# A convolution-and-experts block: a layer norm centred by another engine, small loads from another queue, and 64x64 products on four quadrants

### What does this kernel compute?

```python
a = pair_repr @ Wa + ba
b = pair_repr @ Wb + bb
g = jax.nn.sigmoid(pair_repr @ Wg + bg)
ab = jnp.einsum('bijk,bikl->bijl', a, b)
return g * ab @ Wo + bo
...
m = jnp.mean(v, axis=1, keepdims=True)
s = jnp.var(v, axis=1, keepdims=True)
return (v - m) / jnp.sqrt(s + eps)
...
x = x + _L0_conv_ref(_ln_c(x), ...)
t = _to_tokens(x)
t = t + _L0_ffn_ref(_ln_t(t), router_w, w1, w2, w3)
```

### Which lines change?

The diff has three parts that do not depend on each other, and what follows from them.

*Small loads.* The eleven loads of biases, router weights and the row of `bb` go from SP's list to the head of ACT's list.

*First layer norm.* DVE now only sums over the channels and turns the sum into a negated mean (`negated_means`); POOL adds it to the group (`centre`, which POOL already did in the second layer norm). POOL's memset of `w2_all` comes after these four. Of each half of the image, DVE copies image 0 and ACT image 1 into `x_pairs`; ACT's second copy stands behind its first two groups of `xt`. The four weight copies of ACT come one after each square.

*Products.* `Wa`, `Wg` and `Wb` are held as 64x64 weights, once for each image. For odd channels the product with `Wa` of image 0 is written to the upper half of the partitions and that of image 1 to the lower half, so that the four products of a group stand in all four quadrants; `a` is kept with even and odd channels apart (`a_par`). `Wb` and the products of `a` and `b` go by 16 channels with even and odd ones in turn in the two pairs of quadrants and in two PSUM banks; the last product swaps odd channels back. `Wg` stays on the two diagonal quadrants. `a_and_gate` and `b_of_channels` take turns group by group.

```diff
@@ -124,6 +124,7 @@
         a_mat = sb("a_mat", [P, H, C])
         x_pairs = a_mat[:, :, :].rearrange("p a b -> p (a b)").rearrange(
             "p (h b w) -> p h b w", h=HH, b=B)
+        a_par = a_mat[:, :, :].rearrange("p a b -> p (a b)").rearrange("p (i h c) -> p i h c", i=2, h=H)
         x1 = a_mat
         g_mat = sb("g_mat", [P, H, C])
         ln2 = g_mat
...
@@ -324,17 +326,6 @@
             sp.wait_ge(s_stz, 2)
             load_stage(0)
 
-            sp.wait_ge(s_zero, 4)
...
-            sp.dma_start(bb_row[:, :], bb.partition_broadcast(P)).then_inc(s_wc, 16)
             load_w2(0)
...
@@ -414,19 +405,24 @@
             g.affine_select(out=before[:, :], in_=before[:, :], compare_op=ALU.is_gt, fill=0.0, base=0,
                             pattern=[[1, P]], channel_multiplier=-1).then_inc(s_const, 1)
 
-            pool.wait_ge(s_zero, 4)
+            pool.wait_ge(s_zero, 2)
             for b in range(B):
                 s = slice(b * W, (b + 1) * W)
-                for dst, src in ((wa_s[s, :], Wa), (wg_d[s, s], Wg), (wb_s[s, :], Wb), (wo_d[s, s], Wo)):
+                for dst, src in ((wa_s[s, :], Wa), (wg_s[s, :], Wg), (wb_s[s, :], Wb), (wo_d[s, s], Wo)):
                     pool.dma_start(dst, src).then_inc(s_wp, 16)
 
             g.memset(zeros[:, :], 0.0).then_inc(m_tz, 1)
+
+            def centre(src, dst, gr, base):
+                pool.wait_ge(s_mean, base + gr + 1)
+                g.tensor_tensor(group(dst, gr), group(src, gr), per_row_group(1, gr).unsqueeze(2).to_broadcast([P, GH, C]),
+                                ALU.add).then_inc(s_cen, 1)
+
+            for gr in range(LN_GROUPS):
+                centre(xt, ln1, gr, 0)
             g.memset(w2_all[:, :, :, :], 0.0).then_inc(s_const, 1)
-
             for gr in range(LN_GROUPS):
-                pool.wait_ge(s_mean, gr + 1)
-                g.tensor_tensor(group(ln2, gr), group(x1, gr), per_row_group(1, gr).unsqueeze(2).to_broadcast([P, GH, C]),
-                                ALU.add).then_inc(s_cen, 1)
+                centre(x1, ln2, gr, LN_GROUPS)
 
             pool.wait_ge(s_x1st, 16)
             g.tensor_copy(count_lo, iota_bf[:, 0:LO_A].unsqueeze(2).to_broadcast([P, LO_A, HK_BATCH])).then_inc(s_cu, 1)
@@ -465,9 +461,25 @@
         def _(act):
             a = nc.scalar
 
-            for g in range(LN_GROUPS):
-                act.wait_ge(s_xt, g + 1)
-                a.copy(group(xt, g).rearrange("p h c -> p (h c)"), bank2(g)).then_inc(s_xc, 1)
+            act.wait_ge(s_zero, 2)
+            for b in range(B):
+                s = slice(b * W, (b + 1) * W)
+                for i, src in ((1, bg), (2, bo)):
+                    act.dma_start(bias[s, i:i + 1], src.unsqueeze(1)).then_inc(s_wc, 16)
+
+                for half in range(2):
+                    act.dma_start(bias[b * W + half:(b + 1) * W:2, 0:1],
+                                  ba[half * HH:(half + 1) * HH].unsqueeze(1)).then_inc(s_wc, 16)
+                act.dma_start(rw_d[s, b * E:(b + 1) * E], router_w.rearrange("e c -> c e")).then_inc(s_wc, 16)
+            act.dma_start(bb_row[:, :], bb.partition_broadcast(P)).then_inc(s_wc, 16)
+
+            for q in range(2):
+                act.wait_ge(s_x[q], 32)
+                hs = slice(q * HH // 2, (q + 1) * HH // 2)
+                a.copy(x_pairs[:, hs, 1, :], x_in[:, 1, hs, :]).then_inc(s_xpa, 1)
+                for g in (2 * q, 2 * q + 1):
+                    act.wait_ge(s_xt, g + 1)
+                    a.copy(group(xt, g).rearrange("p h c -> p (h c)"), bank2(g)).then_inc(s_xc, 1)
 
             def w13_copies(experts):
                 for e in experts:
             act.wait_ge(s_var, LN_GROUPS)
             a.activation(per_row(3), per_row(2), ACT.Sqrt, bias=eps[:, 0:1], scale=1.0 / C).then_inc(s_std, 1)
             a.activation(table[:, :], eps[:, 0:1], ACT.Sigmoid)
             act.wait_ge(s_wc, N_BIAS * 16)
-            for n in range(8):
-                act.wait_ge(s_ag, 2 * n + 1)
-                a.activation(span(a_mat, n), ps[:, n % 2, :], ACT.Identity, bias=bias[:, 0:1]).then_inc(s_aev, 1)
-                act.wait_ge(s_ag, 2 * n + 2)
-                a.activation(span(g_mat, n), ps[:, 2 + n % 2, :], ACT.Sigmoid, bias=bias[:, 1:2]).then_inc(s_gev, 1)
+            for u in range(LN_GROUPS):
+                act.wait_ge(s_ag, 2 * u + 1)
+                for odd in range(2):
+                    a.activation(group(a_par[:, odd, :, :], u).rearrange("p h c -> p (h c)"), ps[:, odd, :],
+                                 ACT.Identity, bias=bias[:, 0:1]).then_inc(s_aev, 1)
+                act.wait_ge(s_ag, 2 * u + 2)
+                for i in range(2):
+                    a.activation(span(g_mat, 2 * u + i), ps[:, 2 + i, :], ACT.Sigmoid, bias=bias[:, 1:2]).then_inc(s_gev, 1)
             w13_copies(range(SE, E))
             act.wait_ge(s_const, 8)
...
@@ -590,11 +605,9 @@
             v.memset(eps[:, 0:1], EPS_CONV)
             note(v.memset(eps[:, 1:2], EPS_FFN))
 
-            def centre(src, dst, g, ready):
-                ready()
+            def negated_means(src, g):
                 link(v.reduce_sum(per_row_group(0, g), group(src, g), axis=AX_X))
-                v.scalar_tensor_tensor(group(dst, g), per_row_group(0, g).unsqueeze(2).to_broadcast([P, GH, C]),
-                                       -1.0 / C, group(src, g), ALU.mult, ALU.add).then_inc(s_cen, 1)
+                v.tensor_scalar(per_row_group(1, g), per_row_group(0, g), -1.0 / C, None, ALU.mult).then_inc(s_mean, 1)
 
             def variance(g, base):
                 dve.wait_ge(s_sq, base + g + 1)
@@ -621,20 +634,18 @@
             for q in range(2):
                 dve.wait_ge(s_x[q], 32)
                 hs = slice(q * HH // 2, (q + 1) * HH // 2)
-                v.tensor_copy(x_pairs[:, hs, :, :].rearrange("p h b w -> p b h w"), x_in[:, :, hs, :]).then_inc(s_xp, 1)
+                v.tensor_copy(x_pairs[:, hs, 0, :], x_in[:, 0, hs, :]).then_inc(s_xp, 1)
 
             for g in range(LN_GROUPS):
-                centre(xt, ln1, g, lambda: dve.wait_ge(s_xc, g + 1))
+                dve.wait_ge(s_xc, g + 1)
+                negated_means(xt, g)
                 if g >= 1:
                     variance(g - 1, 0)
             variance(LN_GROUPS - 1, 0)
 
             dve.wait_ge(s_wc, N_BIAS * 16)
             dve.wait_ge(s_wp, N_MATRIX * 16)
-            for b in range(B):
-                s = slice(b * W, (b + 1) * W)
-                ins = v.tensor_copy(wa_d[s, s].rearrange("p (h a) -> p a h", a=2), wa_s[s, :].rearrange("p (a h) -> p a h", a=2))
-            ins.then_inc(s_wa, 1)
+            v.tensor_copy(wa_p[:, :].rearrange("p (h a) -> p a h", a=2), wa_s[:, :].rearrange("p (a h) -> p a h", a=2)).then_inc(s_wa, 1)
             dve.wait_ge(s_rwc, 1)
             v.tensor_copy(rw_c[:, :], ps[:, 4, 0:2 * E]).then_inc(s_rwk, 1)
             dve.wait_ge(s_std, 1)
@@ -644,17 +655,20 @@
                                 per_row_group(3, g).unsqueeze(2).to_broadcast([P, GH, C]),
                                 ALU.mult).then_inc(s_ln1, 1)
 
-            for q in range(8):
-                dve.wait_ge(s_bp, q + 1)
-                v.tensor_tensor(b_mat[:, 8 * q:8 * q + 8, :], ps[:, 4 + q % 4, :].rearrange("p (c l) -> p c l", c=8),
-                                bb_row[:, :].unsqueeze(1).to_broadcast([P, 8, W]), ALU.add).then_inc(s_bev, 1)
+            for u in range(4):
+                dve.wait_ge(s_bp, u + 1)
+                for odd in range(2):
+                    v.tensor_tensor(b_mat[:, 16 * u + odd:16 * (u + 1):2, :], ps[:, 4 + 2 * (u % 2) + odd, :].rearrange("p (c l) -> p c l", c=8),
+                                    bb_row[:, :].unsqueeze(1).to_broadcast([P, 8, W]), ALU.add).then_inc(s_bev, 1)
 
             dve.wait_ge(s_gev, 8)
-            for q in range(8):
-                dve.wait_ge(s_ab, q + 1)
-                v.tensor_tensor(gated[:, :, 8 * q:8 * q + 8].rearrange("p h c -> p c h"),
-                                ps[:, q % 4, :].rearrange("p (c h) -> p c h", c=8),
-                                g_mat[:, :, 8 * q:8 * q + 8].rearrange("p h c -> p c h"), ALU.mult).then_inc(s_gd, 1)
+            for u in range(4):
+                dve.wait_ge(s_ab, u + 1)
+                for odd in range(2):
+                    own = slice(16 * u + odd, 16 * (u + 1), 2)
+                    v.tensor_tensor(gated[:, :, own].rearrange("p h c -> p c h"),
+                                    ps[:, 2 * (u % 2) + odd, :].rearrange("p (c h) -> p c h", c=8),
+                                    g_mat[:, :, own].rearrange("p h c -> p c h"), ALU.mult).then_inc(s_gd, 1)
 
             for g in range(LN_GROUPS):
                 for n in (2 * g, 2 * g + 1):
@@ -960,35 +974,50 @@
             pe.wait_ge(s_rwk, 3)
             t_.matmul(ps[:, 4, 0:2 * E], centre_c[:, :], rw_d[:, :], start=True, stop=True).then_inc(s_rwc, 1)
 
-            def a_and_gate(ns):
-                for n in ns:
-                    if n % 2 == 0:
```

(89 more changed lines are left out.)

33 lines of the change are left out of this document (13 added, 20 removed).

### Where does the old version spend its time?

The page is one execution under the profiler, slowest core; times in us unless marked ns, Lnnn a source line. Parts: engine busy times, 40 slices in busy tenths (PEclk is TensorE's granted clock), DMA queues, the critical chain, the costliest instruction groups (busy, mean ns, idle before and its releaser), DMA issues.

```text
span 550.2 us, 11400 instructions
## 1 busy us (share of the span) xinstructions
PE 438.9 (80%) x3772; PEld 330.6 (60%) x3772; DVE 350.0 (64%) x807; ACT 224.5 (41%) x487; POOL 299.3 (54%) x317
## 2 busy tenths in 40 slices
PE   0649999910739999999999999898898898888514
PEld 0527786800627777777777776666665676666313
DVE  3862247898974667777777777566566666666335
ACT  0753321669003444444444444444443444434201
POOL 7000002300037777777777777777777777777710
PEclk9959989755767999999999999999999999999955
DMA  8450010301525544554454454444444444458167
GB/s 185 98 124 1 2 53 1 154 25 81 243 71 184 185 168 157 177 169 164 166 170 168 167 171 168 166 132 160 167 130 164 147 150 166 161 135 248 53 239 226
DMA packets 47370, 78.35 MB, mean 142 GB/s; under 512 B 21040, under 2 KB 30256, under 8 KB 46960
## 3 DMA queue, kind: packets, MB, share of 16 engines
q1 hardware_dynamic: 38000, 63.33, 32.7%
q0 software_dynamic: 9344, 14.69, 11.5%
HBM read 22.81 MB, written 13.30 MB: 66 GB/s over the span
## 4 chain that ended last, share of the span: by engine, by line
PE 44%; POOL 25%; DVE 10%; issue 10%; DMA 5%; ACT 5%; SPq 0%; POOLq 0%; DVEq 0%; ACTq 0%
PE ps L1092 16%; POOL y_rows_of_picks L446 13%; POOL loop_mem L440 11%; PE ps L1105 9%; ACT arena L528 3%; PE ps L1071 3%; PE ps L983 3%; PE ps L1006 3%; DMA loop_mem<-token_rows,gather_idx 2%; PE ps L1095 2%; PE ps L970 2%; PE ps L971 1%; PE ps L1077 1%; DMA arena<-x_dram 1%; DVE g_mat L756 1%
## 5 line engine op out<-in xcount | busy, mean ns | idle before, releaser
L440 POOL DMA_INDIRECT loop_mem<-token_rows,gather_idx x142 | 139.6, 983 | 90.2 <-DVE gather_idx L795 47.2
L1092 PE MATMUL ps<-x_tile,w_ring 64*128 64x256 f32 x1420 | 174.7, 390 | 0.0
L446 POOL DMA_INDIRECT y_rows_of_picks<-loop_mem,scatter_idx x142 | 140.4, 989 | 43.3 <-issue 40.8
L827 DVE TENSOR_TENSOR a_mat<-loop_mem,ps 128x512 f32<-128x512 f32 x142 | 97.7, 688 | 97.8 <-ACT loop_mem L543 91.0
L1092 PEld LDWEIGHTS ps<-x_tile,w_ring 64*128 64x128 f32 x1420 | 132.8, 189 | 40.3 <-issue 27.2
L543 ACT ACTIVATE loop_mem<-ps 128x512 f32<-128x512 f32 x142 | 84.8, 597 | 98.3 <-PE ps L1092 98.3
L1105 PE MATMUL ps<-a_mat,w_ring 128*64 128x256 f32 x852 | 107.6, 388 | 0.0
L553 ACT COPY y_both<-ps 128x256 f32<-128x256 f32 x71 | 26.4, 372 | 119.3 <-PE ps L1105 119.3
L1105 PEld LDWEIGHTS ps<-a_mat,w_ring 128*64 128x64 f32 x852 | 54.8, 136 | 32.4 <-issue 11.0
L428 POOL TENSOR_TENSOR g_mat<-a_mat,stat 128x1024 f32<-128x1024 f32 x4 | 7.6, 1902 | 87.3 <-DVE stat L666 87.3
L1071 PE MATMUL ps<-ident,loop_mem 128*128 128x128 f32 x142 | 31.1, 302 | 26.5 <-DMA loop_mem<-token_rows,gather_idx 26.4
(11 more groups left out here) (168 smaller groups left out, 465.0 us busy)
## 6 DMA issues: line engine op xcount, KB each, us to landing
w_ring<-w_all SPq DMA_DIRECT2D x71, 384.0 KB
w_ring<-w_all SPq DMA_DIRECT2D x71, 192.0 KB
token_rows<-arena SPq DMA_DIRECT2D x1, 4352.0 KB, 11.8
loop_mem<-L_ffn_w_dram SPq DMA_DIRECT2D x16, 160.0 KB
loop_mem<-token_rows,gather_idx POOLq DMA_INDIRECT x142
y_rows_of_picks<-loop_mem,scatter_idx POOLq DMA_INDIRECT x142
arena<-x_dram SPq DMA_DIRECT2D x4, 512.0 KB, 8.3
x_rows<-a_mat SPq DMA_DIRECT2D x1, 2048.0 KB, 7.8
```

Of the source, the lines that this page charges most:

```text
L440: g.indirect_dma_start(x_rows[j][:, q, :], None, rows_dram, bass.IndirectOffsetOnAxis(ap=gather_idx[:, t, q:q + 1], axis=0)).then_inc(m_x[ ...
L446: g.indirect_dma_start(y_dram, bass.IndirectOffsetOnAxis(ap=scatter_idx[:, t, q:q + 1], axis=0), y_rows[j][:, q * C:(q + 1) * C], None).th ...
L827: v.tensor_tensor(h, silu_buf[p], ps[:, 2 * p + 1, :], ALU.mult).then_inc(m_hd, 1)
L1092: ins = t_.matmul(ps[:, bank, c % 2 * TILE:(c % 2 + 1) * TILE], w13_ring[j % RING][k, c * P:(c + 1) * P], x_tile[j % RING][k, :], start=Tr ...
```

### What were the times without the change?

| what | value |
|---|---|
| median of three runs | 552.22 us |
| the profiled execution's own time | 552.29 us |
| its span on the core | 550.2 us |
| PE busy | 438.9 us (80%) |
| DVE busy | 350.0 us (64%) |
| POOL busy | 299.3 us (54%) |
| ACT busy | 224.5 us (41%) |
| chain that ended last, by engine | PE 44%, POOL 25%, DVE 10%, issue 10% |

### What happened to the run time?

The kernel now needs 1.7% less time.

The full change takes 543.65 us (runs of 541.26, 543.46 and 543.84) against 551.98 for the kernel before in the same session: 0.983 of its time, 95% interval 0.981 to 0.986. A second series gave 543.49 (five runs, 540.91 to 543.9), ratio 0.9833, interval 0.9811 to 0.9855. A ninth run took 657.24 us with a mean granted clock of 0.639, where the others have 0.902 to 0.907; it ran in a slower state and is left out of the median. The forecast was 540 with a range of 537.5 to 555: faster as forecast, but 3.65 us above the forecast time. Six of the eight runs lie between 543.1 and 543.9 and two near 541; the first profile is of a run near 541, so a second one, of a run of 543.49, is read beside it.

The account below looks back on a forecast made before the run. Nothing bounds the whole span; up to 88.28 us, a load-and-centre chain bounds stage 1 and PE stages 2 and 3. +2.1 - 9.9 - 4.65 = -12.4 us on 552.29 gives 540; range 537.5 to 555.

Parts of the forecast that it names:

- The quadrants: Products of `Wa`, `Wb` and `a` by `b`: four quadrants side by side, narrow passes near 28 ns instead of 57; chance 0.52.
- no gain: Rival for products on quadrants sharing rows: they take turns, pace stays near 57 ns, +4.5 us, 556.8; chance 0.16.
- only `Wa`: Rival: only the `Wa` products gain, their operand being read nearly in sequence; +1.0 us, 553.3; chance 0.14.
- one narrow set: Rival: only `Wb` or only the `a` by `b` products gain, or both gain half; about 546.5 us; chance 0.18.
- Stage 2: First scaled group to the end of the `Wa`, `Wg` and `Wb` products: 20.7 us instead of 30.57, 9.9 less.
- the `Wb` passes: Narrow products in stage 2: 64 passes at half of 3.63 us, 1.82.
- Exactly a half: Price of four quadrants, taken as half the former time; possible range from half to no gain, nearest rows being column halves.
- Stage 3: Products of `a` and `b` up to the output products: DVE's copies end last, 12.1 us instead of 16.72, 4.65 less.
- Stage 1: Loading and centring up to the first scaling: 2.1 us later; bounds 3 us earlier to 5 us later.
- The late second copy on ScalarE: Image copy in stage 1, behind two evacuations: PE resumes at 18.3, fourth evacuation ends at 23.1 instead of 20.17, 2.9 later.
- The issues on ScalarE: Small loads at the start of stage 1: priced as on SP, 7.08 us, ending at 9.9; PE starts at 12.4.
- The chain from there to the last variance: Squares, sums, means and centring after the fourth evacuation in stage 1: 10.8 us instead of 11.64, 0.8 gained.

Follow-up runs that it names:

- `parts_ab`: Kernel before with only the small loads, image copies, first centring and weight copies changed, every product as before; 555.34 us against 551.81.

### Why was the prediction right and where it missed?

**The quadrants: right.** Products on quadrants that share rows run side by side; narrow passes went from 55 to 30 and 34 ns where 28 was forecast. The rivals "no gain", "only `Wa`" and "one narrow set" are out: both sets gained, and a group's `a` products take 0.90 us in the chain at the full clock, where 0.86 was forecast. The long runs of narrow `Wb` passes account for some 6 of the 8.0 us that stage 2 gained; how the rest divides between `Wa` and the new order of the products no run separates.

**Stage 2: the term of the `Wb` passes was too small.** 22.55 us were measured in both profiles, 20.7 forecast. Up to the first long run of `Wb` passes, at 43.82 in the first profile, the forecast is off by 0.2 us (8.5 instead of 8.3). The rest is those passes, whose three long runs took 2.02, 2.01 and 4.46 us (43.82 to 45.84, 48.57 to 50.58, 53.32 to 57.78) where 1.82, 1.82 and 3.64 were forecast, 1.2 us together, and `a` with gate at 2.73 instead of 2.58, twice. "Exactly a half" came from the column halves of the earlier trace rows, whose operands are not read at a step; a bound on both sides, with the half as the lower one, would have been the honest use of that row.

**Stage 3: right.** 12.06 and 12.14 us against 12.1, with DVE ending last, two copies to a piece. "TensorEngine Tiling (Array Packing)" of the Trainium skill (PSUM Bottleneck) says that with a faster TensorE the copy out of PSUM may become the bottleneck; DVE's copies back to back from 66.09 us agree.

**Stage 1: the mechanism right, the sizes missed.** The late second copy on ScalarE is shown by the 2.14 us that PE waits for it, and the fourth evacuation ended at 23.02 in the second profile where 23.1 was forecast. The issues on ScalarE took 7.73 us in the first profile, from 2.85 to 10.58, and 7.38 in the second, and not 7.08, which put PE's start at 13.09 and 12.75 instead of 12.4. The chain from there to the last variance took 10.32 us instead of 10.8. So the first scaling came 1.4 us later in the second profile and 0.3 in the first, instead of 2.1. What was missed is that the transposes' pace is itself uncertain by 1.5 us from one execution to the next. In time the loss is larger than forecast: 3.5 us in `parts_ab`, of which a trace shows 1.4 ahead of the first scaling; where the rest lies stays open.

**The output products: the step that wasn't there.** The sum ended where the output products start: -12.4 against -12.39 measured in the first profile, which agrees only because a smaller loss in stage 1 and a smaller gain in stage 2 cancel (+0.3 - 8.0 - 4.66). In the second it is -11.2. Behind that point nothing was counted, and 1.4 to 2.95 us are lost there. The sentence that DVE ends last in stage 3 already says that PE will wait, and the earlier trace rows show what PE's clock does after a stretch with little to do; the two were not put together. For the run of 543.49: +1.4 - 8.0 - 4.6 + 2.95 = -8.25, and the gathers start 8.23 us earlier.

### What carries over to other kernels?

When a change makes TensorE wait for another engine, look at the products that come next: their clock is part of the price, unless their pace is set by reading a stepping operand. Here it cost wide products 1.4 to 2.95 us in the traces. Before more of the array is used for small products, look at the step of their operands; sequential reading on two quadrants (29.4 ns) was worth as much as four quadrants with a step (30.0 to 34.3), and both together gave 14.9. And when copies are shared out to an engine that evacuates for the same reader, count when it comes to them: 0.5 us saved on DVE's copy cost 3.6 us.

### What did the runs show of the chip that was not expected?

Two executions of one kernel had the same 16 transposes at 1.94 and 3.44 us. The granted clock reads 1.00 around them in both profiles, so that column does not tell them apart. The ratio of the two times, 1.77, is near that of the two levels of the clock, 2.4 and 1.2 GHz; that the level differed is an inference from the pace alone. "TensorE: Matmul & The Clock Gate" of the Trainium skill (Part 1) says that the number of products that run cold differs between runs of the same kernel, and these two profiles, read by their pace, agree.

Narrow products on a free quadrant overtake earlier ones. In the full change four `Wb` passes start ahead of the last two gate passes, which stand before them in PE's list. The gate products use the two diagonal quadrants, and the first odd channel's `Wb` products, four passes, the other two; the trace does not name the quadrant (PE's timeline):

```profile
42.06 1.50 PE L995 MATMUL ps<-arena,wg_s 64*64 64x512 f32 x6
42.98 0.44 PE L1008 MATMUL ps<-wb_s,arena 64*64 64x64 f32 x4
43.40 0.60 PE L995 MATMUL ps<-arena,wg_s 64*64 64x512 f32 x2
43.82 2.29 PE L1008 MATMUL ps<-wb_s,arena 64*64 64x64 f32 x60
```
